# A graph network in stages on one core: where the statistics, the last hop and the final blocks run

**Profiler page.** One profiled execution on the slowest core, in us unless ns is written; L12 is line 12 of the kernel. 1 busy time (PEld: TensorE's weight loads), 2 busy tenths in 40 slices (PEclk: granted clock), 3 DMA queues, 4 the chain that ended last, 5 costly groups with the idle time before them and its releaser, 6 DMA issues. The chain is left out here.

```text
span 5873.6 us, 89940 instructions
## 1 busy us (share of the span) xinstructions
PE 3921.1 (67%) x22528; PEld 2988.2 (51%) x22528; DVE 2972.0 (51%) x9995; ACT 2196.1 (37%) x4898; POOL 2082.3 (35%) x2160
## 2 busy tenths in 40 slices
PE   4248778788788777778501555886668888895332
PEld 1035555566566665655401552665556666674332
DVE  2025555555455576766555873344434444445553
ACT  3226565544355555555400764121004333341000
POOL 3757677500144322220173000551000433104776
PEclk9999899999898888988855777787669888896555
DMA  1023466555444444443342336333434433345442
GB/s 45 2 52 95 115 165 166 154 141 137 110 119 124 108 121 117 122 114 92 94 113 72 101 98 178 102 116 100 118 104 138 120 115 111 116 143 99 70 70 54
DMA packets 1007091, 635.89 MB, mean 108 GB/s; under 512 B 859443, under 2 KB 944738, under 8 KB 1006840
## 3 DMA queue, kind: packets, MB, share of 16 engines
q1 hardware_dynamic: 937976, 549.28, 33.9%
q0 software_dynamic: 68992, 85.36, 7.3%
HBM read 315.91 MB, written 320.33 MB: 108 GB/s over the span
## 5 line engine op out<-in xcount | busy, mean ns | idle before, releaser
L329 POOL DMA_INDIRECT ringG<-T,stg x980 | 941.7, 961 | 2945.4 <-DVE stg L338 2655.4
L468 PE MATMUL ps<-Wd,ringG 128*96 128x128 f32 x1960 | 409.9, 326 | 542.9 <-issue 250.6
L468 PEld LDWEIGHTS ps<-Wd,ringG 128*96 128x96 f32 x1960 | 318.5, 202 | 604.1 <-issue 604.1
L368 DVE TENSOR_TENSOR_SCAN zT<-keepT,zT,ps 96x512 f32<-96x512 f32 x343 | 435.7, 1270 | 328.4 <-PE ps L468 230.9
L517 ACT ACTIVATE sdv<-mv,epsc 128x4 f32<-128x4 f32 x196 | 58.3, 297 | 930.8 <-DVE mv L404 930.3
L1721 DVE TENSOR_REDUCE dss<-wq 125x4 f32<-125x384 f32 (+1 forms) x252 | 139.3, 553 | 508.4 <-ACT wq L1704 508.4
L1684 PE MATMUL ps<-AN,wh 97*125 97x128 f32 (+1 forms) x2016 | 386.8, 272 | 0.0
L1683 PE MATMUL ps<-cent,w 96*125 96x128 f32 (+1 forms) x2016 | 386.1, 272 | 0.0
L1462 PE MATMUL ps<-cent,wx 96*125 96x128 f32 x1600 | 351.4, 305 | 39.2 <-DVE wh L1532 38.4
L1463 PE MATMUL ps<-W3C,wh 97*125 97x128 f32 x1600 | 341.8, 298 | 0.0
L1541 DVE TENSOR_TENSOR wq<-wq,wc 125x384 f32<-125x384 f32 x200 | 103.7, 556 | 464.4 <-ACT wq L1507 463.8
(11 more groups left out here) (344 smaller groups left out, 9589.8 us busy)
## 6 DMA issues: line engine op xcount, KB each, us to landing
ringS<-T SPq DMA_DIRECT2D x294, 192.0 KB
T<-ringO SPq DMA_DIRECT2D x245, 192.0 KB, 2.2
wx<-in_xT SPq DMA_DIRECT2D x200, 187.5 KB
T<-wc SPq DMA_DIRECT2D x200, 187.5 KB
T<-wq SPq DMA_DIRECT2D x200, 187.5 KB
X2T<-w SPq DMA_DIRECT2D x200, 187.5 KB, 5.6
w<-X2T SPq DMA_DIRECT2D x200, 187.5 KB
out_x<-wc SPq DMA_DIRECT2D x200, 187.5 KB
```

The source lines that it names most:

```text
L329: pool.indirect_dma_start(ring[:, j, t, :], None, table, bass.IndirectOffsetOnAxis(ap=stg[:, k, TG * j + t:TG * j + t + 1], axis=0)).then_ ...
L368: dve.tensor_tensor_scan(zT[0:D, b], keepT[0:D, ds(g * GW, GW)], ps[0:D, ZB + b], last, ALU.mult, ALU.add).then_inc(S("z"), 1)
L468: ins = pe.matmul(o, ringG[:, j, t], Wd[:, b, t], start=True, stop=not p["own"])
```

**Starting point.**

| | before |
|---|---|
| median of 3 runs | 5875.91 us (5854.97 to 5879.49) |
| the profiled execution's own time | 5875.39 us |
| its span in the profile | 5873.6 us |
| TensorE products / weight loads busy | 67% / 51% of the span |
| VectorE, ScalarE, GpSimd busy | 51%, 37%, 35% |
| mean granted clock of TensorE | 0.829 |
| HBM traffic | 635.89 MB, mean 108 GB/s |

**Reference program.**

```
x = layernorm(x + three gcn_conv with relu(...))          # gather h[src], segment sum over dst
x = layernorm(x + tanh(graph attention(x)))               # softmax over the edges of a node
# third layer
node_feat = batchnorm(relu(x @ W_node + b))               # mean and variance over all 100,000 nodes
edge_feat = batchnorm(relu(edge_attr @ W_edge + b))       # ... over all 25,000 edges
message   = batchnorm(relu([x[row], x[col], edge_feat] @ W_msg + b))
x = layernorm(x + segment_sum(message, col) + node_feat)
# fourth layer: two hops of neighbour means
neigh1 = mean_agg(x);  neigh2 = mean_agg(neigh1)
x = layernorm(x + 0.5 * neigh1 + 0.5 * neigh2)
```

**Change tried.** It does five things. Seven chain turns (`dense0`), without statistics, run beside the table's scatter, where the edge statistics (`emlp`) stood; the third convolution has 7 chain turns beside it instead of 14. The 27 blocks whose chain runs outside `dense1` leave their statistics out, and `stats` computes them (28 blocks, one of them twice) beside the attention gathers, from the stored columns, together with the edge statistics. The joining stage loads into four buffers instead of two, and adds its three parts on VectorE before one product, in place of three products. The end turn is rolled: each engine works on sub-block c with one step, and on sub-blocks c-2 and c-3 with the others, with the sum on VectorE and one row product instead of two. The second hop writes its result to a table with 21 end turns beside it (28 stay beside the first hop), and a stage of its own (`put`) loads that table and scatters it to the output.

```diff
+DENSE0 = NI
+STATS = 4
...
-        def att_sp(p):
+        def att_sp(p, e, d):
             sp = nc.sync
             for j in range(NJ):
                 load_group(p, sp, 0, j)
+                emlp_load(e, 0, j)
+            for c in range(CH):
+                stats_load(d, 0, c)
             def turn(i, last):
                 def group(j):
...
+                        emlp_load(e, i + 1, j)
+                    for b, c in stats_of(j):
+                        if not (last and b == STATS - 1):
+                            sp.wait_ge(R("pn"), dat(d, "pn", (i * STATS + b) * CH + c + 1))
+                            sp.nop(nofuse=True)
+                            stats_load(d, i * STATS + b + 1, c)
                 spread(p["beside"], i, p["dense_sp"], group)
             with sp.Fori(0, NI - 1) as i:
                 turn(i, False)
...
+            act.wait_ge(S("sq"), at(p, "sq", g))
+            act.activation(wh[0:D, 0:GW], ps[0:D, DB + j % 2, 0:GW], ACT.Relu,
+                           accum_out=stE[:, 0, ds(g, 1)]).then_inc(S("th"), 1)
+            act.wait_ge(S("th"), at(p, "th", g + 1))
+            act.activation(wh[0:D, 0:GW], wh[0:D, 0:GW], ACT.Square,
+                           accum_out=stE[:, 1, ds(g, 1)]).then_inc(S("sq"), 1)
+        def stats_load(p, i, c):
+            nc.sync.dma_start(cols(w2, p, c), columns(p["x"], p, i, c)).then_inc(R(f"ld{c}"), 16)
+            load_mask(p, i, c)
+        def stats_of(j):
+            n = STATS * CH
+            return [divmod(q, CH) for q in range(n * j // NJ, n * (j + 1) // NJ)]
+        def stats_bank(p, c):
+            return ps[0:D, DB + 2 + c % 2, 0:CR * p["sub"]]
+        def stats_pe(p, i, c):
+            pe = nc.tensor
+            g = i * CH + c + 1
+            pe.wait_ge(R(f"ld{c}"), dat(p, f"ld{c}", (i + 1) * 16))
+            pe.wait_ge(R(f"mk{c}"), dat(p, f"mk{c}", (i + 1) * 16))
+            pe.wait_ge(R("rn"), dat(p, "rn", g - 2))
+            pe.wait_ge(R("qn"), dat(p, "qn", g - CH))
+            pe.matmul(stats_bank(p, c), WN[:], cols(w2, p, c, D + 1), start=True, stop=True).then_inc(R("pn"), 1)
+        def stats_act(p, i, c):
+            act = nc.scalar
+            g = i * CH + c + 1
+            k = i * CH + c
+            act.wait_ge(R("pn"), dat(p, "pn", g))
+            act.activation(cols(wx, p, c), stats_bank(p, c), ACT.Relu, bias=col[:, B_N:B_N + 1],
+                           accum_out=stN[:, 0, ds(k, 1)]).then_inc(R("rn"), 1)
+            act.wait_ge(R("rn"), dat(p, "rn", g))
+            act.activation(cols(wx, p, c), cols(wx, p, c), ACT.Square,
+                           accum_out=stN[:, 1, ds(k, 1)]).then_inc(R("qn"), 1)
+        def att_pe(p, e, d):
+            dense_pe_start(d)
+            with nc.tensor.Fori(0, NI) as i:
                 for j in range(NJ):
...
+                    emlp_pe(e, i, j)
+                    for b, c in stats_of(j):
+                        stats_pe(d, i * STATS + b, c)
+        def att_act(p, e, d):
+            with nc.scalar.Fori(0, NI) as i:
                 for j in range(NJ):
...
+                    emlp_act(e, i, j)
+                    for b, c in stats_of(j):
+                        stats_act(d, i * STATS + b, c)
...
+        def join_rows(j, rows_):
+            ring = lambda r: r.rearrange("p j t f -> p (j t f)")
+            return (wc[:], wq[:], ring(ringG), ring(ringS))[j % JOIN_SETS][0:rows_, 0:3 * GW]
...
-                sp.dma_start(join_buf(j % 2)[:, 0:2], NDT[g]).then_inc(S(f"m{j}"), 16)
-                sp.dma_start(join_buf(j % 2)[:, 2], AGG[g]).then_inc(S(f"r{j}"), 16)
-                sp.dma_start((wc, wq)[j % 2][D:D + 2, 2 * GW:3 * GW],
+                sp.dma_start(join_buf(j)[:, 0:2], NDT[g]).then_inc(S(f"m{j}"), 16)
+                sp.dma_start(join_buf(j)[:, 2], AGG[g]).then_inc(S(f"r{j}"), 16)
+                sp.dma_start(join_rows(j, D + 2)[D:D + 2, 2 * GW:3 * GW],
                              LINE[0:2].rearrange("r (g e) -> g r e", e=GW)[g]).then_inc(S(f"s{j}"), 16)
             def store(i, j):
...
-                        load(i, j + 1)
+                    if j + ahead < NJ:
+                        load(i, j + ahead)
+                    elif not last:
+                        load(i + 1, j + ahead - NJ)
                     if j:
                         store(i, j - 1)
                 store(i, NJ - 1)
+            for j in range(ahead):
...
-                        pe.wait_ge(S(f"{r}{j}"), at(p, f"{r}{j}", (i + 1) * 16))
+                    pe.wait_ge(S(f"s{j}"), at(p, f"s{j}", (i + 1) * 16))
+                    pe.wait_ge(S("u"), at(p, "u", g + 1))
                     pe.wait_ge(S("y"), at(p, "y", before(i, j)))
                     for t in range(TG):
                         o = ps[:, OB + j % 2, t * P:(t + 1) * P]
                         e = slice(t * P, (t + 1) * P)
-                        pe.matmul(o, join_buf(j % 2)[:, 0, e], cent[:], start=True, stop=False)
-                        pe.matmul(o, join_buf(j % 2)[:, 1, e], AN[0:D], start=False, stop=False)
-                        ins = pe.matmul(o, (wc, wq)[j % 2][0:D + 2, 2 * GW + t * P:2 * GW + (t + 1) * P], AM[:],
-                                        start=False, stop=True)
+                        ins = pe.matmul(o, join_rows(j, D + 2)[:, 2 * GW + t * P:2 * GW + (t + 1) * P], CM[:],
+                                        start=True, stop=True)
                     ins.then_inc(S("cv"), 1)
+        def joined(p, i, j):
+            dve = nc.vector
+            g = i * NJ + j
+            x = join_buf(j)
+            dve.wait_ge(S(f"m{j}"), at(p, f"m{j}", (i + 1) * 16))
+            dve.scalar_tensor_tensor(out=x[:, 0], in0=x[:, 1], scalar=col[:, A_N:A_N + 1], in1=x[:, 0],
+                                     op0=ALU.mult, op1=ALU.add).then_inc(S("th"), 1)
+            dve.wait_ge(S("th"), at(p, "th", g + 1))
+            dve.wait_ge(S(f"r{j}"), at(p, f"r{j}", (i + 1) * 16))
+            dve.scalar_tensor_tensor(out=x[:, 2], in0=x[:, 2], scalar=col[:, A_M:A_M + 1], in1=x[:, 0],
+                                     op0=ALU.mult, op1=ALU.add).then_inc(S("u"), 1)
         def join_dve(p):
             with nc.vector.Fori(0, NI) as i:
+                joined(p, i, 0)
                 for j in range(NJ):
+                    if j + 1 < NJ:
+                        joined(p, i, j + 1)
                     ln_sum(p, i, j)
                     if j:
                         ln_scale(p, i, j - 1)
                 ln_scale(p, i, NJ - 1)
...
+            for i in range(NI):
                 for j in range(NJ):
...
+                    if i:
+                        pool.wait_ge(S(f"w{j}"), at(p, f"w{j}", i * (16 * TG)))
+                        pool.nop(nofuse=True)
+                        pool.sem_inc(S(f"o{j}"), 16)
+                    pool.wait_ge(S(put_key(i, j)), at(p, put_key(i, j), (i // 3 + 1) * 16))
+                    pool.nop(nofuse=True)
+                    for t in range(TG):
...
                     sp.dma_start(columns(p["to"], p, i, c), cols(w2, p, c)).then_inc(R(f"o{c}"), 16)
-                    if not last:
...
                     ins.then_inc(R("t2"), 1)
-                if step == 9:
...
+        def end_back(i, c, lag):
+            return (i, c - lag) if c >= lag else (i - 1, c - lag + CH)
+        def end_walk(lags, p, i, between, opening=False):
+            for c in range(CH):
+                for step, lag in lags:
+                    if c >= lag or not opening:
+                        step(p, *end_back(i, c, lag))
+                if c % 2:
+                    between(c // 2)
...
+            else:
+                sp.dma_start(block_rows(p["to"], p, i, c), flat(wc, p, c)).then_inc(R(f"ro{c}"), 16)
+        def end_next(p, i, c):
+            sp = nc.sync
+            if not is_last(p, i):
+                sp.wait_ge(R("un"), dat(p, "un", i * CH + c + 1))
+                sp.nop(nofuse=True)
+                load_end(p, i + 1, c)
+        END_SP = ((end_next, 1), (end_store, 3))
         def end_sp_start(p):
             for c in range(CH):
                 load_end(p, 0, c)
...
+        def end_product(p, i, c):
+            pe = nc.tensor
+            pe.wait_ge(R(f"ld{c}"), dat(p, f"ld{c}", (i + 1) * 16))
+            pe.wait_ge(R("y"), dat(p, "y", i * CH + c + 1 - CH))
+            pe.matmul(bank(p, c), WN[0:D], cols(w2, p, c), start=True, stop=True).then_inc(R("pn"), 1)
+        def end_rows(p, i, c):
+            pe = nc.tensor
+            pe.wait_ge(R("un"), dat(p, "un", i * CH + c + 1))
+            for q in range(CR):
+                ins = pe.matmul(ps[0:p["sub"], DB + c, q * P:(q + 1) * P], part(wh, p, c, q, D + 1), CN[:],
+                                start=True, stop=True)
+            ins.then_inc(R("p3"), 1)
+        END_PE = ((end_product, 0), (end_rows, 2))
+        def end_pe_start(p):
+            dense_pe_start(p)
+            end_walk(END_PE, p, 0, nothing, opening=True)
...
+            end_walk(END_PE, p, i, between)
...
```

(182 more changed lines are left out.)

112 lines of the change are left out of this document (50 added, 62 removed).

**Estimate beforehand.** The kernel was taken as barrier-closed stages, each with its own limit and priced by itself. Terms -270 - 55 + 50 - 95 - 20 - 60 - 88 = -538; since stages rarely give all, 5400 us, range 5290 to 5540.

**Effect.** The kernel now needs 5.8% less time.

The changed kernel takes 5537.97 us (median of 4 runs, 5525.35 to 5539.54) against 5877.7 us (before, median of 4): a ratio of 0.9425, interval 0.9398 to 0.9453. The profiled execution spans 5536.6 us.

A forecast was written before the change was run, and what follows sets the result against it.

The forecast's parts named there:

- third convolution: Third convolution with seven chain turns beside it instead of 14: 7 x 31 + 49 x 4 = 410 us, minus 270.
- attention gathers: Statistics beside the attention gathers: 112 ScalarE blocks and 49 edge groups, 275 us, with waits 310, plus 50.
- joining stage: Joining stage: deeper loads, a third of the products, two more VectorE operations; 5.2 us a group, 255 us, minus 95.
- second hop: Second hop with 21 turns and 49 groups: 430 us, a close of 10, a bare scatter of 258; minus 88.
- first hop: End turns beside the first hop, rolled to about 10 us each: 60 us less.
- stages rarely give all: Allowance for the whole kernel: the summed gain of 538 us was predicted as 5400 us.
- the early ones: Seven chain turns beside the table scatter, where TensorE has little to do: 217 us and a filling, hidden.
- Leaving the statistics out of the other chain turns: Chain turns outside the third convolution, at 31 us each without statistics: 55 us less.
- bare scatter: Output scatter in its own stage after the second hop: 196 x 1.3 = 258 us.
- The price of a group: Each of the 49 groups in the second hop was priced at 4.5 us.
- its ways to be slower: Second hop plus 135, attention stage plus 260, early turns plus 100, third convolution gaining only 150: about 5990 us; slower 0.03.
- source stage: End turns in the source stage, rolled to about 10 us each: 20 us less.

**Why the prediction was right in direction and range, and where its sum failed.**

The forecast was 5400 us with a range of 5290 to 5540; the measured 5538 us lies 2 us inside its slow edge. The kernel gained 338 us where the terms summed to 538, so the sum itself (5338 us) was 200 us too fast. That the range held is owed to the allowance added because "stages rarely give all", and in the end to luck.

The main cause of the gain is the seven chain turns that moved from beside the third convolution to beside the scatter of the table. Put back, with their statistics, they cost 237 us (5775 us in place of 5538). How much of this is the move and how much the statistics was not measured apart. The forecast reasoned that chain turns run one after the other in each engine's program, so that a turn fewer beside a pass is a turn less time, and that the early ones would hide behind GpSimd's 196 scatters. Both held: the third convolution fell from 701 to 468 us, and the stretch to the first product behind the scatter went from 363 to 365 us, with TensorE busy 182 us of the scatter's 252 instead of 88.

The second cause is the joining stage, 348 to 232 us (forecast 255). The forecast named deeper loads and fewer products together. With two buffers and the same single product the stage took 377 us and VectorE waited 153 us for loads, with four buffers 5 us, so without the deeper loads there is no gain; four buffers with the old three products were not tried.

The attention gathers grew by 30 us (forecast 50). The forecast made ScalarE the limit, at 275 us and 310 with waits; ScalarE was busy 229 and TensorE 272 of 290 us, at a mean granted clock of 0.56, near the lower of its two levels (1.2 GHz), where a product of 500 columns took 0.99 us (0.60 in the end turns of before that ran alone, at a clock of 0.99). TensorE, which the forecast did not price, was thus the busier of the two; that it held the stage was not tested.

Leaving the statistics out of the other chain turns was to give 55 us. The rest of the chain gave 24, the second convolution nothing (431 to 430 us). What holds that stage when its turns get shorter was not tried. An edge pass whose code is the same took 307 us instead of 283, at a granted clock of 0.73 instead of 0.78; it was as slow with the early turns taken out, and its cause stays open.

The step that failed is the second hop: 21 end turns of 10 us and 49 groups of 4.5 us, 430 us, 10 us for the stage's end and a bare scatter of 258, together 88 us less than before. They took 578 and 269 us, 61 more than before, a miss of 149 us. With what the runs measured, it divides as follows.

- The price of a group: 40 us. The turns alone took 190 us and the hop alone, with the hot row out of the way, 290, together 480 where 440 were forecast. The turns were cheaper than forecast (9.0 us each), the groups dearer: 290 / 49 = 5.9 us each, VectorE busy 257 / 49 = 5.2 of them. The 4.5 us had no source in the forecast, and the trace of before already had VectorE busy 266 us in the 49 groups of this hop, 5.4 us each.
- The placing: 33 us. With the zeros spread, turns and groups took 513 us together and 480 apart; the whole kernel took 5468 and 5439 us (21 us apart by the ratios). Rolling and the sum on VectorE had made VectorE busy 150 of the end turn's 190 us, where it was 108 of 249, and the hop's groups need it for 257 of 290. Two pieces of work that want the same engine have little to hide behind each other: 150 + 257 = 407 us of VectorE work was already close to the whole 430. Why placing them together is even slower than one behind the other is not shown; TensorE's granted clock was 0.71 there, against 0.97 in the turns alone and 0.63 in the hop alone.
- The hot row: 65 us of the stage, 70 of the kernel. All lanes without a neighbour row read the same row of zeros, and such a gather packet held a DMA engine 506 ns; with the zeros spread over 128 rows it was 106 ns, a store of the stage landed in 2.8 us instead of 7.7, and the kernel took 5468 us. In the old stage spreading the row took some 220 ns off a gather packet (an estimate from the queue's share, 29.0% and 12.6% of 535 us, with the scatter's packets unchanged), but GpSimd set the pace there and the time did not change. The Trainium skill ("DMA: Bandwidth & Descriptors", section "SWDGE vs HWDGE vs iDMA") says that each DMA engine takes its queues in turn. The trace fits that, since the slow packets of one queue went with later landings in another (the 7.7 us); the turns themselves are in no view.
- The bare scatter: 11 us, 269 for 258.

Against the old stage, this part of the change is a loss: with hop and scatter put back in one stage, and the rolled turns alone ahead of it, the kernel takes 5411 us, 127 less. The hot row is 70 us of that and the placing 29; some 28 are left for the split itself, since the old stage overlaps VectorE's norms with 392 indirect transfers and takes 535 us, and a bare hop of 290 and a bare scatter of 266 take 556. The forecast had named this stage first among its ways to be slower (650 us before the scatter, where 578 came).

The rolled end turn did better than forecast: 9.0 us alone (190 us for 21), against 11.3 before and 10 in the sum. In the source stage it gave 27 us. In the first hop 40 came where 60 were forecast; the forecast's own price, 28 turns at 1.3 us less, is only 36. At 9.0 us a turn, a group of that hop rose to (503 - 28 x 9.0) / 49 = 5.1 us, from (543 - 28 x 11.3) / 49 = 4.6. By the forecast's 36 and 31 us a chain turn (estimates), a group of the third convolution likewise rose from 4.0 to 5.1 us and one of the second from 3.7 to 4.3. So the form of the sum, turns plus groups at a fixed price, is itself too simple: where turns got shorter, groups got dearer. What sets the price of a group was not tried.

**What to carry to other kernels.**

Price work that is moved beside a stage by the engine that both want: add up the busy time of each engine over the two, and take the largest sum as the floor, rather than a fixed price for each piece. It is only a floor: 407 us of VectorE work took 513 us here. A large gain came from work with idle engines on both sides (TensorE beside GpSimd's scatters) and a loss from two pieces that both keep VectorE busy (150 of 190 and 257 of 290 us). When a stage that one engine paces gets new traffic, ask what its slow transfers did unseen: a row that many gathers share cost nothing in a stage that GpSimd paced, and 70 us where stores and loads needed the same DMA engines.

**What was not expected of the hardware.**

A gather whose lanes mostly read one and the same row costs the DMA engines about five times as much per 1.5 KB packet (506 ns against 99 to 106 ns when rows differ), and issuing a store on another queue then took up to 8.7 us, at a median of 0.41. The TensorE products beside the attention gathers ran at a granted clock of 0.56 although TensorE was busy 272 of 290 us.
